# Attention stage: two heads' score products on the two row halves of TensorE, turns and mixed products alternating

### What does this kernel compute?

```python
q = (x @ Wq + bq).reshape(b, s, H, HD)
k = (x @ Wk + bk).reshape(b, s, H, HD)
v = (x @ Wv + bv).reshape(b, s, H, HD)
scores = jnp.einsum('bqhd,bkhd->bhqk', q, k) / jnp.sqrt(jnp.float32(HD))
attn = jax.nn.softmax(scores, axis=-1)
o = jnp.einsum('bhqk,bkhd->bqhd', attn, v).reshape(b, s, d) @ Wo + bo
```

### What does the change do?

A step is now one tile of both heads. q is kept once, and each score product contracts over the 64 rows of its own head; the two heads' products of one part of the columns follow each other on the upper and the lower row half of TensorE, into different PSUM banks. The six score products of a tile stand in one block at the step's end. Ahead of it the 20 turns of an earlier tile (five groups of four) alternate with the mix of the tile before that (five pieces of two blocks). VectorE now copies the scores out of PSUM, scaled and negated, with the row's minimum; ScalarE takes the exponential in place in SBUF. The mixed tile is turned back into a free part of the bank that holds mixed itself, so that the next tile's mix waits until the result of this one has been stored. Three of the five turn groups (0, 1 and 4) are copied by ScalarE, two (2 and 3) by VectorE.

```diff
-            q_t = b.sb(stage, "q_t", [128, 2, NODES])
+            GROUPED = 5
+            q_t = b.sb(stage, "q_t", [128, NODES])
-            probs = b.sb(stage, "probs", [P, 2, NODES])
-            probs_t = b.sb(stage, "probs_t", [P, 4, T, P])
+            probs = b.sb(stage, "probs", [P, 2, 2, NODES])
+            probs_t = b.sb(stage, "probs_t", [P, 2, T, 2, P])
...
+            back = mixed[0:P, 128:256]
...
-                @block.gpsimd
-                def _(pool):
-                    for h in range(2):
-                        pool.memset(q_t[HD * (1 - h):HD * (2 - h), h], 0.0).then_inc(zeros_ok, 1)
...
+                    def turn(i, k, g):
+                        if not 0 <= k < T:
                             return
-                        n = U * i + k
...
+                        n = T * i + k
+                        if g < 2:
+                            pe.wait_ge(probs_ok, 2 * n + g + 1)
+                        if g == 0:
+                            pe.wait_ge(copied[GROUPED - 1], n + 1)
                         else:
+                            pe.wait_ge(copied[g - 1], n + 1)
+                        for x, (s, h) in enumerate(members(g)):
+                            ins = pe.transpose(turned[0:P, P * x:P * x + P], probs[:, k % 2, h, P * s:P * s + P], keep.ident[0:P, 0:P])
+                        ins.then_inc(turned_ok[g], 1)
+
+                    def mix(i, t, s0, s1):
...
+                            pe.wait_ge(back_out, m + 1)
+                            for g in range(GROUPED - 1):
+                                pe.wait_ge(copied[g], m + 1)
+                            pe.wait_ge(copied[GROUPED - 1], m + 2)
+                        for s in range(s0, s1):
                             for h in range(2):
                                 rows = slice(HD * h, HD * h + HD)
-                                ins = pe.matmul(mixed[rows, 0:P], vals_now[:, s, h], probs_t[:, (2 * t + h) % 4, s],
+                                ins = pe.matmul(mixed[rows, 0:P], vals_now[:, s, h], probs_t[:, t % 2, s, h],
                                                 start=(s == 0), stop=(s == T - 1), tile_position=(0, HD * h))
...
+                        pe.wait_ge(mixed_out, m + 1)
+                        pe.transpose(back, mixed_t[:, t % 2], keep.ident[:]).then_inc(back_ok, 1)
+
+                    def score(i, j, part):
+                        c0, w = COLS[part]
+                        if j == 0:
+                            pe.wait_ge(k_ok, 3 * i + part + 1)
+                            pe.wait_ge(q_ok, 3 * i + part + 1)
+                        elif part == 0:
+                            pe.wait_ge(shift_ok, 2 * (T * i + j))
+                        for h in range(2):
+                            rows = slice(HD * h, HD * h + HD)
+                            ins = pe.matmul(scores[0:P, h, c0:c0 + w], q_t[rows, P * j:P * j + P], k_t[rows, c0:c0 + w],
+                                            start=True, stop=True, tile_position=(HD * h, 0))
...
                     def steps(i, last=False):
                         for j in range(STEPS):
...
-                            for part, (c0, w) in enumerate(COLS):
-                                if j < U:
-                                    ins = pe.matmul(scores[0:P, h, c0:c0 + w], q_t[:, h, P * t:P * t + P], k_t[:, c0:c0 + w],
-                                                    start=True, stop=True)
-                                elif part == 0 and not last:
-                                    project(x)
-                                turn(i, j, part)
-                                mix(i, j, max(0, 2 * part - 1), 2 * part + 1)
...
+                            mix(i, j - 3, 0, 2)
+                            for g in range(4):
+                                turn(i, j - 2, g)
+                                mix(i, j - 3, 2 * g + 2, 2 * g + 4)
+                            turn(i, j - 2, 4)
+                            for part in range(3):
+                                third(i, j, part, last)
+                            turn_back(i, j - 3)
...
ScalarE:
+                            copy(i, j - 2, 0)
+                            copy(i, j - 2, 1)
+                            if 1 <= j <= T:
+                                for h in range(2):
+                                    exp(i, j - 1, h)
+                            copy(i, j - 2, 4)
...
VectorE:
+                        v.tensor_scalar(probs[:, t % 2, h], scores[0:P, h, 0:NODES], -S, 3e38, ALU.mult, ALU.min,
+                                        accum_out=shift[:, t % 2, h:h + 1]).then_inc(shift_ok, 1)
...
+                            if 1 <= j <= T:
+                                for h in range(2):
+                                    least(i, j - 1, h)
+                            copy(i, j - 2, 2)
+                            mixed_copy(i, j - 3)
...
+                            copy(i, j - 2, 3)
...
+                            finish(i, j - 3)
```

More of the change, by code:

```diff
@@ L630, in attention @@
     PAIRS = H // 2
-    U = 2 * T
     with ExitStack() as ctx:
@@ L685, in attention @@
         with ExitStack() as stage:
-            S, HALF = HD ** -0.5, T // 2
+            S = HD ** -0.5
             KEPT = 8
-            q_t = b.sb(stage, "q_t", [128, 2, NODES])
+            GROUPED = 5
+            q_t = b.sb(stage, "q_t", [128, NODES])
             k_t = b.sb(stage, "k_t", [128, NODES])
-            zeros_ok = b.sem(stage, "q_zeros_ok")
-            probs = b.sb(stage, "probs", [P, 2, NODES])
-            probs_t = b.sb(stage, "probs_t", [P, 4, T, P])
+            probs = b.sb(stage, "probs", [P, 2, 2, NODES])
+            probs_t = b.sb(stage, "probs_t", [P, 2, T, 2, P])
             mixed_t = b.sb(stage, "mixed_t", [128, 2, P])
-            top = b.sb(stage, "top", [P, 2])
-            shift = b.sb(stage, "neg_max", [P, 2])
+            shift = b.sb(stage, "neg_max", [P, 2, 2])
             bq_now = b.sb(stage, "bq_now", [128, 1])
@@ L710, in attention @@
             scores_ok = b.sem(stage, "scores_ok")
-            max_ok = b.sem(stage, "max_ok")
             shift_ok = b.sem(stage, "shift_ok")
             probs_ok = b.sem(stage, "probs_ok")
-            turned_ok = [b.sem(stage, f"turned_ok{q}") for q in range(3)]
-            copied = [b.sem(stage, f"copied{q}") for q in range(3)]
+            turned_ok = [b.sem(stage, f"turned_ok{g}") for g in range(GROUPED)]
+            copied = [b.sem(stage, f"copied{g}") for g in range(GROUPED)]
             mixed_ok = b.sem(stage, "mixed_ok")
@@ L720, in attention, with members, kept_at, copy_of @@
             back_out = b.sem(stage, "back_out")
[L726 to L738, removed]
+            STEPS = T + 4
+            def members(g):
+                if g == GROUPED - 1:
+                    return [(s, h) for s in range(8, T) for h in range(2)]
+                return [(s, g % 2) for s in range(4 * (g // 2), 4 * (g // 2) + 4)]
+            def kept_at(k, g):
+                if g == GROUPED - 1:
+                    return probs_t[:, k % 2, 8:T].rearrange("p s h d -> p (s h) d")
+                s0 = 4 * (g // 2)
+                return probs_t[:, k % 2, s0:s0 + 4, g % 2]
+            def copy_of(g):
+                return turned[0:P, 0:4 * P].rearrange("p (s d) -> p s d", s=4)
             with nc.Block() as block:
-                @block.gpsimd
-                def _(pool):
-                    for h in range(2):
-                        pool.memset(q_t[HD * (1 - h):HD * (2 - h), h], 0.0).then_inc(zeros_ok, 1)
                 @block.sync
@@ L757, in project @@
                     def project(x):
-                        c0, w = COLS[x % 3]
+                        c0, w = COLS[x // 2]
                         for c in range(C):
-                            ins = pe.matmul(scores[:, x // 3, c0:c0 + w], w_qk[:, 1 - x // 3, c], y_t[:, c, c0:c0 + w],
+                            ins = pe.matmul(scores[:, x % 2, c0:c0 + w], w_qk[:, 1 - x % 2, c], y_t[:, c, c0:c0 + w],
                                             start=(c == 0), stop=(c == C - 1))
                         ins.then_inc(proj_ok, 1)
-                    def turn(i, j, q):
-                        k = turning(j)
-                        if k is None:
+                    def turn(i, k, g):
+                        if not 0 <= k < T:
                             return
-                        n = U * i + k
[L770 to L774, removed]
-                        else:
[L776 to L785, removed]
+                        n = T * i + k
[3 more added lines that the diff above has]
+                            pe.wait_ge(copied[GROUPED - 1], n + 1)
+                        else:
+                            pe.wait_ge(copied[g - 1], n + 1)
[3 more added lines that the diff above has]
+                    def mix(i, t, s0, s1):
+                        if not 0 <= t < T:
                             return
@@ L788, in mix @@
                         if s0 == 0:
```

(157 more changed lines are left out.)

### What did one profiled run look like?

One profiled execution on the slowest core, in us unless ns is written; L12 is line 12 of the kernel. 1 busy time (PEld: TensorE's weight loads), 2 busy tenths in 40 slices (PEclk: granted clock), 3 DMA queues, 4 the chain that ended last, 5 costly groups with the idle time before them and its releaser, 6 DMA issues. The chain is left out here.

```text
span 2200.6 us, 23590 instructions
## 1 busy us (share of the span) xinstructions
PE 1759.7 (80%) x7151; PEld 939.0 (43%) x7152; DVE 1053.0 (48%) x1802; ACT 626.7 (28%) x1043; POOL 249.6 (11%) x156
## 2 busy tenths in 40 slices
PE   0997996999999999975899999999636005777778
PEld 0664443456565665644344444444222001222245
DVE  3997157144343444444111111111056778999861
ACT  0222121044343434411111110111011007777632
POOL 0000033000000000032000000000203004444420
PEclk9999998999999999996899999999868558999969
DMA  5002032100000000041643248200323111001010
GB/s 177 2 2 71 16 88 59 32 10 1 10 0 10 0 0 1 1 188 39 256 154 133 95 182 318 100 19 14 65 83 124 59 42 64 37 32 45 1 44 4
DMA packets 91375, 141.78 MB, mean 64 GB/s; under 512 B 40930, under 2 KB 49274, under 8 KB 87226
## 3 DMA queue, kind: packets, MB, share of 16 engines
q1 hardware_dynamic: 81802, 126.79, 16.7%
q10 hardware_dynamic: 5040, 9.18, 1.2%
q0 software_dynamic: 4480, 5.14, 1.1%
HBM read 117.08 MB, written 23.99 MB: 64 GB/s over the span
## 5 line engine op out<-in xcount | busy, mean ns | idle before, releaser
L1822 PE MATMUL gat_sums<-weight,w_now 125*65 125x512 f32 (+1 forms) x480 | 193.7, 544 | 85.4 <-ACT weight L1777 84.6
L1319 PE MATMUL up<-w,y 128*128 x544 | 240.1, 599 | 6.4 <-issue 4.8
L1342 PE MATMUL down<-w,o 128*128 x544 | 238.1, 596 | 3.2 <-ACT o L1380 3.2
L837 PE MATMUL scores<-k_t,q_t 128*125 128x512 f32 (+1 forms) x480 | 220.6, 548 | 4.3 <-ACT probs L895 4.3
L1380 ACT ACTIVATE o<-hid_turned,b_now 128x128 f32<-128x128 f32 x272 | 72.2, 416 | 414.6 <-PE hid_turned L1329 414.6
L1857 DVE SCALAR_TENSOR_TENSOR far<-shift_rows,minus_now,far 125x1250 f32<-125x1250 f32 x80 | 179.2, 2269 | 14.5 <-ACT far L1749 13.7
L779 PEld LDWEIGHTS turned<-ident,probs 125*125 125x125 f32 x800 | 118.0, 187 | 101.0 <-issue 61.9
L1319 PEld LDWEIGHTS up<-w,y 128*128 128x128 f32 x544 | 102.7, 191 | 133.9 <-issue 133.9
L1342 PEld LDWEIGHTS down<-w,o 128*128 128x128 f32 x544 | 102.6, 191 | 126.6 <-issue 126.6
L303 PE MATMUL sums<-hot_src,hot_dst 128*125 128x512 bf16 (+1 forms) x600 | 114.1, 347 | 52.4 <-DVE hot_src L286 52.3
L1418 DVE COPY y<-up 128x512 f32<-128x512 f32 x68 | 47.0, 692 | 224.3 <-PE up L1319 224.3
(11 more groups left out here) (302 smaller groups left out, 2194.3 us busy)
## 6 DMA issues: line engine op xcount, KB each, us to landing
w<-in_L_ffn_W SPq DMA_DIRECT2D x16, 4096.0 KB, 14.8
shift_rows<-shifts_rows SPq DMA_DIRECT2D x16, 610.4 KB
worth_rows<-worth_part SPq DMA_DIRECT2D x10, 610.4 KB
worth<-worth_rows SPq DMA_DIRECT2D x1, 6103.5 KB
src_halves<-halves_rows SPq DMA_DIRECT2D x8, 610.4 KB
slots_in<-zeros SPq DMA_DIRECT2D x1, 4608.0 KB, 26.5
y<-slots_in ACTq DMA_DIRECT2D x18, 256.0 KB, 3.1
slots_out<-y ACTq DMA_DIRECT2D x17, 256.0 KB, 2.1
```

Of the source, the lines that this page charges most:

```text
L837: ins = pe.matmul(scores[0:P, h, c0:c0 + w], q_t[:, h, P * t:P * t + P], k_t[:, c0:c0 + w], start=True, stop=True)
L1319: ins = pe.matmul(up[:, f % 2], rows_t[:, c], w[:, c, 512 * f:512 * f + 512], start=(c == 0), stop=(c == C - 1))
L1342: ins = pe.matmul(down[:], hid_t[:, f], w[:, f], start=(f == 0), stop=(f == FB - 1))
L1822: ins = pe.matmul(sums[0:WIDE, u, c0:c0 + w], w_now[:, u, s], weight[:, j % 2, c0:c0 + w], start=(s == 0), stop=(s == T - 1))
```

### What were the times without the change?

| | |
|---|---|
| median of 3 runs | 2202.62 us (2197.38 to 2205.28) |
| profiled execution | 2202.79 us, span 2200.6 us |
| TensorE busy (PE) | 1759.7 us, 80% of the span |
| VectorE busy (DVE) | 1053.0 us, 48% |
| ScalarE busy (ACT) | 626.7 us, 28% |
| attention's heads, first to last score product | 449 to 935 us of the span |

### Did it help?

Change in run time: +1.6%.

| | before | after |
|---|---|---|
| median | 2200.7 us | 2234.31 us |
| ratio to before, 95% interval | | 1.0155 (1.013 to 1.018) |
| profiled execution, span | 2200.6 us | 2231.0 us |
| first score product to last copy of mixed | 498.1 us | 534.4 us |

What follows compares the result with a forecast made beforehand. TensorE was taken as the bound in the heads' loop, busy all 50 us of the stretch. About eight steps in each of four pairs add 29 us, the zero fill returns about 4: 2202.6 + 25 gives 2228 us, range 2178 to 2268.

Steps and rivals of the forecast that it cites:

- Score work halves: In the heads' loop, a tile's scores fall from 5.5 to 2.6 us in pairs, removing 2.9 us of work a tile.
- halves that do not run side by side: Case for the paired scores: a tile takes 2.9 us more and the time passes 2300 us; held for unlikely.
- The chain of a step: In the heads' loop, waits for the turns' bank, scores, turn back and store sum to 11.6 us a tile, 0.9 more.
- The step before the change: In the heads' loop before: 73 records a tile, 340 records in 50 us, so 10.7 us a tile.
- Filling and draining taken as even: At each pair's start and end: filling and draining were taken as even, adding nothing to the forecast.
- The zero fill: Ahead of the first projection: the zero fill it waited for gives back about 4 us.
- The other side: Shorter handovers, turn back and store hidden behind scores: tile 9.9 us, time 2172 us; faster by over 0.3%: 0.30.

### Why the direction and the time were right, and two of the steps wrong

**The main cause.** The change took about 2.0 us of score work from TensorE for each tile (a block of the twelve score records took 4.36 us undisturbed before, 2.37 after) and put 2.2 us of idle TensorE into each step, which had almost none: the waits for the one bank of turns and for the store of the tile before lost the scores that had stood in front of them. On top, idle gaps in the first two steps of each pair (2.95 us, then four of 0.68 to 0.84) let the granted clock fall from 1.00, to a mean of 0.66 over 15 us at the second pair. Of the 36.3 us by which the loop grew, 18 are the clock at the starts, shown by keeping TensorE at work in those gaps (2213.3 us instead of 2234.3); about 12 are the 28 regular steps, 11.30 us instead of 10.92, one of them slowed to 13.0 by a granted clock of 0.52 over 3.4 us; the remaining 6 are the net of longer ends of pairs and otherwise shorter starts. That the waits took what the pairing gave is shown by putting the scores back between the turns (2181.7 us, a step of 10.32; part of that time is clock), by taking the store's wait away (2203.4 us, 10.48), and by both together with the clock held: 2149.0 us and a step of 9.50, under the 2201 us and 10.92 before the change.

**Score work halves: right; the work saved was less.** The prediction took 2.6 us for a tile's paired scores; they took 2.37. It put the work removed at 2.9 us, from 5.5 us of busy time that a tile's scores showed among the turns; block against block it was 2.0 (4.36 to 2.37). This went only into its price for halves that do not run side by side, not into its sum. A head's six records take 2.26 us over all 128 rows and 2.36 us over 64, and the second head's begin 2.10 us after the first's before the change and 0.01 us after it: running side by side is what counts. With all of the first head's products placed ahead of the second's, the second's still began 0.97 us after the first's; the block took 3.33 us, and the kernel 2289.6 us in one execution. So not even that order kept the heads apart, and no run has them apart on their halves. The Trainium skill, "TensorE: Matmul & The Clock Gate", section "Why this matters for your kernels", says that products in distinct row groups run concurrently, and that a single product over 32 rows takes the time of one over 128. Both agree with this case: two heads on two halves took 2.37 us, and half the rows saved a single head no time (2.36 us against 2.26).

**The chain of a step: right in its links, a little long in its sum.** Forecast were gaps of 1.5, 1.5, 1.6 and 2.3 us between the five groups of turns, 2.6 for the scores and 2.1 from there to the next first turns, 11.6 us. Measured were 1.53, 1.35, 1.53 and 2.26 between groups, 0.63 to the scores, 2.29 to the turn back and 1.70 to the next turns: 11.29. The 0.63 us of the fifth group stood in no term of the forecast, and the two last terms covered it (4.7 us against 4.62).

**The step before the change: mis-sized.** It was worked out as 10.7 us from the number of TensorE records in 50 us, a stretch that holds no whole number of steps. The copies of mixed stand 10.92 us apart. So the excess of a step was 0.38 us (11.30 against 10.92) and not 0.9 (11.6 against 10.7), and the regular steps brought about 12 us instead of the 29 that were forecast.

**Filling and draining taken as even: wrong, and the larger miss.** From tile 7 of a pair to tile 0 of the next it took 52.1 us before and 57.6 after; with the clock held it is 53.6. So 5.5 us a pair were lost there, 4.0 of them to the clock. At full clock the filling was shorter than before (26.0 us from tile 9 to tile 0, 29.3 before) and the draining longer (27.6 us from tile 7 to tile 9, 22.8 before); why the draining grew was not tested. Before, the first tile's steps went on head by head, with scores of one head beside the maximum of the other, the longest gap of TensorE at a start was 1.07 us, and the granted clock stayed at 1.00. The Trainium skill, "TensorE: Matmul & The Clock Gate", section "HAM oscillation — how this bites in real kernels", says that idle gaps between bursts of products, when long enough, bring TensorE back to half its clock. The mean of 0.66 behind the 2.95 us gap at the second pair agrees, though with the scores back between the turns one of four starts with such a gap kept 1.00. That the total came out near the forecast (2234 against 2228 us) is luck, errors that nearly cancelled: 17 us too much for the regular steps, and 24 us (18 of clock, 6 at the ends of pairs) that were not in the sum.

**The zero fill: right in size, but mostly clock.** About 4 us were forecast for the wait of the first projection; the loop's first scores began 3.7 us earlier. TensorE's first projections, before and after:

```profile
429.52 20.07 PE L761 MATMUL scores<-y_t,w_qk 128*128 128x512 f32 x48 [3.39 <-POOL q_t L745]
```

```profile
428.82 17.02 PE L753 MATMUL scores<-y_t,w_qk 128*128 128x512 f32 x48 [1.53 <-PEq L644]
```

They began only 0.7 us earlier and took 3.05 us less: behind the 3.39 us wait their first 6 us ran at a granted clock of 0.50, and at 1.00 in the kernel without the fill. In the other kernels without the fill the first scores began 4 to 7 us earlier. No run takes the fill out alone.

**The other side: real, but not in this kernel.** The rival was that the store hides behind other work and a tile takes 9.9 us. It does so only where the turn back has another bank: then a step is 10.48 us, and with the scores between the turns 9.50.

### What carries over to other kernels?

Work that stands between two uses of one buffer is paid for only beyond the wait it covers; before taking such work out of an interleaved loop, list the waits that it hid and count each one at its full length. Take a step's length from two equal events of neighbouring steps, and not from a count of records in a stretch. An idle gap of the matmul engine at a stage's start can cost twice, once as a gap and once as a lower clock in what follows (here 2.95 us, and then 4.05 us for a block of 2.37), so look at the granted clock on both sides of it, and at several starts.

### What was not expected of the hardware?

The two heads' products overlapped on their row halves even where all of one head's stood ahead of the other's in the program: the second head's first record began 0.97 us after the first head's, beside its third. What sets this lag is open. The granted clock stayed at 1.00 through the 15 us around a start when the first gap held 24 turns of the identity (2.88 us) and the gaps of the next step 24 more, at all four starts; with bare gaps it fell at all four. But it is not the gaps alone: with the scores back between the turns, two starts with the same gaps had means of 0.66 and 1.00 over 15 us, and took 28.0 and 24.1 us.
